# Output weights centred in the norm's bank, and first maxima split between copied and direct tiles, in a six-stage attention kernel

**Profile.** One profiled execution on the slowest core, in us unless ns is written; L12 is line 12 of the kernel. 1 busy time (PEld: TensorE's weight loads), 2 busy tenths in 40 slices (PEclk: granted clock), 3 DMA queues, 4 the chain that ended last, 5 costly groups with the idle time before them and its releaser, 6 DMA issues.

```text
span 1025.5 us, 16449 instructions
## 1 busy us (share of the span) xinstructions
PE 934.7 (91%) x5558; PEld 556.4 (54%) x5558; DVE 692.4 (68%) x1083; ACT 589.8 (58%) x1165; POOL 411.5 (40%) x263
## 2 busy tenths in 40 slices
PE   6789999997799999999887978999999999998776
PEld 3345555552255555555444535776776777765444
DVE  3799889986977887775036626857857857842352
ACT  3577868764477777778745754454454454443354
POOL 3697657643101111100010110775775775764000
PEclk9899999996699999999998995999999999999998
DMA  2467687847365544541030002110100110000000
GB/s 68 156 232 271 221 275 233 311 158 221 78 193 134 141 110 117 133 101 46 2 99 1 1 1 61 57 30 32 55 29 32 55 29 7 23 1 0 1 1 17
DMA packets 54006, 95.67 MB, mean 93 GB/s; under 512 B 12001, under 2 KB 36481, under 8 KB 53810
## 3 DMA queue, kind: packets, MB, share of 16 engines
q1 hardware_dynamic: 48002, 71.79, 24.2%
q10 hardware_dynamic: 5936, 23.00, 6.2%
HBM read 78.01 MB, written 16.68 MB: 92 GB/s over the span
## 4 chain that ended last, share of the span: by engine, by line
PE 60%; DVE 7%; ACT 6%; issue 4%; POOL 2%; DMA 1%; POOLq 0%; ACTq 0%; DVEq 0%
PE ps L1469 11%; PE ps L1492 10%; PE ps L871 8%; PE ps L898 7%; PE ps L840 6%; PE ps L1436 4%; PE ps L931 3%; DVE arena L1016 2%; PE ps L1238 2%; ACT arena L1335 2%; PE ps L1449 2%; POOL arena L1581 1%; PE ps L1510 1%; DVE arena L1284 1%; PE ps L880 1%
## 5 line engine op out<-in xcount | busy, mean ns | idle before, releaser
L1581 POOL TENSOR_TENSOR arena<-arena 128x800 f32<-128x800 f32 x96 | 184.8, 1925 | 113.2 <-ACT arena L1553 112.4
L957 ACT ACTIVATE arena<-ps 128x400 f32<-128x400 f32 (+1 forms) x384 | 167.2, 503 | 60.0 <-PE ps L898 57.1
L996 DVE TENSOR_REDUCE arena<-ps 128x1 f32<-128x512 f32 (+3 forms) x273 | 162.2, 652 | 39.5 <-PE ps L840 36.4
L1553 ACT ACTIVATE arena<-arena 128x400 f32<-128x400 f32 x192 | 101.0, 536 | 133.6 <-DVE arena L1615 133.4
L1615 DVE TENSOR_TENSOR arena<-ps,arena 128x400 f32<-128x400 f32 x192 | 106.4, 568 | 88.5 <-PE ps L1492 88.5
L1469 PE MATMUL ps<-arena 128*128 128x400 f32 (+1 forms) x384 | 150.6, 501 | 0.4 <-issue 0.4
L582 POOL TENSOR_TENSOR arena<-arena 128x800 f32<-128x800 f32 x63 | 118.2, 1893 | 37.8 <-DVE arena L692 20.0
L840 PE MATMUL ps<-arena 128*128 128x512 bf16 (+3 forms) x312 | 122.6, 403 | 7.2 <-DVE arena L969 3.2
L692 DVE TENSOR_TENSOR_SCAN arena<-ps,arena 128x400 f32<-128x400 f32 x128 | 119.6, 977 | 11.6 <-ACT ps L448 5.1
L898 PE MATMUL ps<-arena 97*128 97x200 bf16 (+1 forms) x768 | 116.9, 251 | 0.0
L313 PE MATMUL ps<-arena,weights_mamba 128*128 128x400 f32 x256 | 96.3, 499 | 0.0
(11 more groups left out here) (211 smaller groups left out, 1332.8 us busy)
## 6 DMA issues: line engine op xcount, KB each, us to landing
arena<-b_rows SPq DMA_DIRECT2D x64, 400.0 KB, 4.2
arena<-k_parts SPq DMA_DIRECT2D x48, 192.0 KB, 4.0
k_parts<-arena ACTq DMA_DIRECT2D x8, 1083.0 KB, 6.9
arena<-k_parts SPq DMA_DIRECT2D x48, 169.0 KB, 3.5
v_rows<-arena ACTq DMA_DIRECT2D x8, 816.0 KB, 10.8
arena<-v_rows SPq DMA_DIRECT2D x8, 816.0 KB, 6.5
ctxT<-ctx_t ACTq DMA_DIRECT2D x8, 722.0 KB, 9.6
ctxT<-ctx_t SPq DMA_DIRECT2D x8, 722.0 KB, 4.2
```

The costliest lines, as they stand in the source:

```text
L957: nc.scalar.activation(PT[kt % 2][0:n, g * HT:(g + 1) * HT], PS[0:n, QK_BANKS[g], 0:HT], ACT.Exp).then_inc(exp_done, 1)
L996: nc.vector.tensor_reduce(MX[0:m, t, c:c + 1], PS[0:m, max_bank(unit), 0:KC[c][1]], X_AXIS, ALU.max).then_inc(mx_read, 1)
L1581: nc.gpsimd.tensor_tensor(DS[0:n, :], PT5[kt % 2][0:n, :], (ZERO if kt == 0 else DS)[0:n, :], ALU.add).then_inc(ds5, 1)
```

**Starting point.**

| what | us |
|---|---|
| time, median of 3 runs (1026.41 to 1029.2) | 1027.82 |
| the profiled execution's own time | 1027.33 |
| its span | 1025.5 |
| TensorE busy with matmuls in the span | 934.7 (91%) |
| VectorE busy | 692.4 (68%) |
| ScalarE busy | 589.8 (58%) |
| GpSimd busy | 411.5 (40%) |
| first maxima, first cross attention: first scan starts, last reduction starts | 246.51, 270.71 |
| first maxima, second cross attention: the same | 621.77, 634.75 |
| norm 2: first square of a half, then last multiply, start | 517.89, 521.80 |
| norm 3: the same | 528.00, 531.78 |
| norm 7: last square, then last multiply, start | 1019.64, 1022.56 |

**Computes.**

```python
x = _layernorm(x + _L0_attn_ref(x, ...))             # Mamba, both directions
x = _layernorm(x + _L0_xattn_ref(x, ctx, ctx, ...))  # 16 heads of 8, softmax over 1444 keys
x = _layernorm(x + _L0_ffn_ref(x, ...))              # real(ifft(fft(x) @ w)) + bias
x = _layernorm(x + _L1_attn_ref(x, ...))             # 16 heads, 4 of keys and values
x = _layernorm(x + _L1_xattn_ref(x, ctx, ...))       # 8 heads of 64
x = _layernorm(x + _L1_ffn_ref(x, ...))              # inner norm, experts, 8 heads, 2*x
# _layernorm: (v - mean(v)) * rsqrt(var(v) + eps) * w + b
# softmax of a cross attention: scores, minus their maximum, exp, over their sum
```

**Patch.** The output weights of the Mamba, cross attention and expert sublayers have their row means subtracted on the chip (a sum on VectorE, the rest on GpSimd); the Fourier constants are centred on the host and the centring matrix is added to the Fourier matrix. `residual` and VectorE's additions go. TensorE writes the centred input and bias into the bank of the norm, and the output product is accumulated onto it. In the first maxima some tiles (9 of 13, and 5 of 7) are copied whole to bf16 by ScalarE and folded by VectorE, the others are reduced by VectorE straight from the bank. The eight matmuls of the second weight product of the second cross attention stand among its first maxima.

```diff
+        def dve_mean(name, w, n):
+            i = WEIGHTS.index(name)
+            if i > 0:
+                nc.vector.wait_ge(centred, i)
+            nc.vector.tensor_reduce(MEAN[0:w.shape[0], 0:n], w, X_AXIS, ALU.add).then_inc(mean_made, 1)
+        def pool_centre(name, w, n):
...
+            nc.gpsimd.tensor_scalar(MEAN[0:parts, 0:n], MEAN[0:parts, 0:n], 1.0 / D, None, ALU.mult).then_inc(mean_made, 1)
...
+            nc.gpsimd.tensor_tensor(w, w, MEAN[0:parts, 0:n].unsqueeze(2).broadcast_to([parts, n, 128]), ALU.subtract).then_inc(centred, 1)
...
+        def pe_residual(k, src, *columns, times=1):
+            for j in range(2):
+                for i in range(times):
+                    nc.tensor.matmul(PS[:, ln_bank(k) + j, 0:HT], wts["centring"], half(src, j), start=(i == 0), stop=False, skip_group_check=True)
+                for c in columns:
+                    nc.tensor.matmul(PS[:, ln_bank(k) + j, 0:HT], wts["centring"], c.broadcast_to([128, HT]), start=False, stop=False, skip_group_check=True)
...
-        def dve_residual(k, bias, bank=4):
...
+        class First:
...
+            def pe(self, kind, k, t, c, queries, keys):
+                at, n = KC[c]
+                m = self.rows(t)
+                if kind == 0 and k >= 3:
+                    nc.tensor.wait_ge(self.copied, k - 2)
+                if kind == 1 and k >= 2:
+                    nc.tensor.wait_ge(self.read, k - 1)
+                nc.tensor.matmul(PS[0:m, self.bank(kind, k), 0:n], queries[:, t * 128:t * 128 + m], keys[:, at:at + n], start=True, stop=True).then_inc(self.scored, 1)
+            def act(self):
...
+                    nc.scalar.activation(self.WHOLE[t % 3][:, at:at + n], PS[:, self.bank(0, k), 0:n], ACT.Copy).then_inc(self.copied, 1)
+            def dve_direct(self, k):
...
+                nc.vector.tensor_reduce(self.MX[0:m, t, c:c + 1], PS[0:m, self.bank(1, k), 0:KC[c][1]], X_AXIS, ALU.max).then_inc(self.read, 1)
+            def dve_fold(self, t):
...
+                nc.vector.tensor_tensor(self.ONCE, self.WHOLE[t % 3][:, 0:724], self.WHOLE[t % 3][:, 720:1444], ALU.max).then_inc(self.once, 1)
...
+                nc.vector.tensor_tensor(self.TWICE, self.ONCE[:, 0:364], self.ONCE[:, 360:724], ALU.max).then_inc(self.twice, 1)
...
+                nc.vector.tensor_tensor(self.THRICE, self.TWICE[:, 0:184], self.TWICE[:, 180:364], ALU.max).then_inc(self.thrice, 1)
...
+                nc.vector.tensor_reduce(self.MXC[:, t:t + 1], self.THRICE, X_AXIS, ALU.max, negate=True).then_inc(self.done, 1)
+            def dve(self, lead, read):
+                for k in range(lead):
+                    self.dve_direct(k)
+                for i in range(max(self.folded, len(self.direct) - lead)):
+                    if i < self.folded:
+                        self.dve_fold(i)
+                    if lead + i < len(self.direct):
+                        self.dve_direct(lead + i)
...
         def pe_xattn0():
-            for i in range(4):
-                m = nc.tensor.matmul(PS[:, 6, 0:1], wts["l0_wo"][:, i, :], wts["l0_bv"][:, i:i + 1], start=(i == 0), stop=(i == 3))
-            m.then_inc(bo_mm, 1)
...
             pe_mt(0)
+            pe_centred(nc.tensor, "l0_wo")
+            for i in range(4):
+                m = nc.tensor.matmul(PS[:, 6, 0:1], wts["l0_wo"][:, i, :], wts["l0_bv"][:, i:i + 1], start=(i == 0), stop=(i == 3))
+            m.then_inc(bo_mm, 1)
...
             denominators(B - 1)
+            pe_residual(2, X[1], BO2)
+            pe_fourier_matrix()
             pe_out(ACC0, wts["l0_wo"], accn_ready, B + 1, 4)
...
         def dve_xattn0_clears():
...
+            nc.vector.wait_ge(ld["l0x"], 16)
+            dve_mean("l0_wo", wts["l0_wo"], 4)
...
+            nc.vector.tensor_tensor(MIX, PS[:, 6, 0:128], wts["centring"], ALU.add).then_inc(ft_ev, 1)
+        def pe_fourier_bias():
...
+            for i, unit in enumerate(FIRST5.units):
+                FIRST5.pe(*unit, QH5[0], CTH[0])
+                if 10 <= i < 18:
+                    pe_product5(1, (i - 10,))
...
         def pe_experts_out():
+            pe_residual(7, X[1], times=2)
...
-        def dve_twice_x():
-        def dve_experts_residual():
...
             pe_xattn0()
-            pe_ln(2, Z, z_ready, 2)
-            pe_fourier_matrix()
+            pe_fourier_bias()
+            pe_var(2)
             pe_fourier()
-            pe_ln(3, Z, z_ready, 4)
+            pe_var(3)
             pe_small(gqa)
+            pe_residual(4, X[1], wts["g_bo"][:, 0:1])
```

More of the change, by code:

```diff
@@ L814, in loads_until, with __init__, bank @@
             return (b - u) * (n // 2) + n
[L816 to L822, removed]
+        class First:
+            def __init__(self, name, spare, tiles, folded, tile_rows, mx, mxc, scored):
+                self.tiles, self.folded, self.rows, self.MX, self.MXC, self.scored = tiles, folded, tile_rows, mx, mxc, scored
+                kinds = ([(t, c) for t in range(folded) for c in range(3)], [(t, c) for t in range(folded, tiles) for c in range(3)])
+                order = sorted(((k + 0.5) / len(units), kind, k) for kind, units in enumerate(kinds) for k in range(len(units)))
+                self.units = [(kind, k, *kinds[kind][k]) for _, kind, k in order]
+                self.place = {(kind, k): i for i, (_, kind, k) in enumerate(order)}
+                self.direct = kinds[1]
+                self.copied, self.read, self.once, self.twice, self.thrice, self.done = (
+                    sem(f"{name}_{n}") for n in ("copied", "read", "folded_once", "folded_twice", "folded_thrice", "maximum"))
+                words = S // 2
+                self.WHOLE = [spare[:, i * words:(i + 1) * words].bitcast(BF16) for i in range(3)]
+                self.ONCE = spare[:, 3 * words:3 * words + 362].bitcast(BF16)
+                self.TWICE = spare[:, 3 * words + 362:3 * words + 544].bitcast(BF16)
+                self.THRICE = spare[:, 3 * words + 544:3 * words + 636].bitcast(BF16)
+            def bank(self, kind, k):
+                return k % 3 if kind == 0 else 3 + k % 2
+            def pe(self, kind, k, t, c, queries, keys):
[7 more added lines that the diff above has]
+            def act(self):
+                for k in range(3 * self.folded):
+                    t, c = k // 3, k % 3
+                    at, n = KC[c]
+                    nc.scalar.wait_ge(self.scored, self.place[0, k] + 1)
+                    if c == 0 and t >= 3:
+                        nc.scalar.wait_ge(self.once, t - 2)
+                    nc.scalar.activation(self.WHOLE[t % 3][:, at:at + n], PS[:, self.bank(0, k), 0:n], ACT.Copy).then_inc(self.copied, 1)
+            def dve_direct(self, k):
+                t, c = self.direct[k]
+                m = self.rows(t)
+                nc.vector.wait_ge(self.scored, self.place[1, k] + 1)
+                nc.vector.tensor_reduce(self.MX[0:m, t, c:c + 1], PS[0:m, self.bank(1, k), 0:KC[c][1]], X_AXIS, ALU.max).then_inc(self.read, 1)
+            def dve_fold(self, t):
+                nc.vector.wait_ge(self.copied, 3 * t + 3)
+                if t >= 1:
+                    nc.vector.wait_ge(self.twice, t)
+                nc.vector.tensor_tensor(self.ONCE, self.WHOLE[t % 3][:, 0:724], self.WHOLE[t % 3][:, 720:1444], ALU.max).then_inc(self.once, 1)
+                nc.vector.wait_ge(self.once, t + 1)
+                if t >= 1:
+                    nc.vector.wait_ge(self.thrice, t)
+                nc.vector.tensor_tensor(self.TWICE, self.ONCE[:, 0:364], self.ONCE[:, 360:724], ALU.max).then_inc(self.twice, 1)
+                nc.vector.wait_ge(self.twice, t + 1)
+                if t >= 1:
+                    nc.vector.wait_ge(self.done, t)
+                nc.vector.tensor_tensor(self.THRICE, self.TWICE[:, 0:184], self.TWICE[:, 180:364], ALU.max).then_inc(self.thrice, 1)
+                nc.vector.wait_ge(self.thrice, t + 1)
+                nc.vector.tensor_reduce(self.MXC[:, t:t + 1], self.THRICE, X_AXIS, ALU.max, negate=True).then_inc(self.done, 1)
[7 more added lines that the diff above has]
+                        self.dve_direct(lead + i)
+                nc.vector.wait_ge(self.read, len(self.direct))
+                nc.vector.tensor_reduce(self.MXC[:, self.folded:self.tiles], self.MX[:, self.folded:self.tiles, :], X_AXIS, ALU.max, negate=True).then_inc(self.done, 1)
+                nc.vector.wait_ge(self.done, self.folded + 1)
+                nc.vector.sem_inc(read, 3 * self.tiles)
@@ L825, in pe_max, with tile_rows @@
+        def tile_rows(t):
+            return 128 if t < TILES - 1 else TLAST
+        FIRST = First("first0", spare, TILES, 9, tile_rows, MX, MXC, mx_mm)
+        def pe_max(unit, u, b):
             t, c = unit // 3, unit % 3
@@ L830, in pe_max @@
                 nc.tensor.wait_ge(qm_ready, b + 1)
[L831 to L840, removed]
+            nc.tensor.wait_ge(mx_read, b * MAXU + unit + (1 if unit in (DEN_SLOT, DEN_SLOT + 1) else 0))
+            if unit == 1:
```

(34 more changed lines are left out.)

155 lines of the change are left out of this document (65 added, 90 removed).

**Predicted.** Nothing was taken to run beside the path: VectorE bounds both first maxima, and engines wait in turn between the loops. Terms summed to minus 9 us, unplaced waits took back 1: 1020 us, 8 in 10 between 1015.5 and 1027.

**After the run.** Run time stayed within half a per cent, down by 0.44%.

The kernel after takes 1024.67 us (median of 20 runs, 1016.77 to 1030.48); the kernel before, run beside it, 1028.67 us (20 runs, 1024.53 to 1032.07). The ratio is 0.9956 with a 95% interval of 0.9939 to 0.9972: faster by 4.5 us, between 2.9 and 6.3 (the medians differ by 4.0). The profiled execution took 1023.18 us, against 1027.33 before.

The account below looks back on a forecast made before the run.

Parts of the forecast that it names:

- The step that failed: First maxima of the first cross attention: 13 tiles fall from 24.3 to 21 us, if bf16 maxima get the doubled rate.
- The price of a folded tile: First maxima: VectorE's bf16 maxima and reduction take 1.55 us a tile with waits at the doubled rate, 2.3 at the single.
- the risk: Strongest way to the other side: bf16 maxima at single rate, both maxima stages longer, about 1029 us; slower had 0.09.
- its premise: Both first maxima: nothing runs beside the path and VectorE is nearly never idle; ScalarE's copies, about 16 us, stay hidden.
- The second first maxima: Second cross attention: the stage, with its 3.78 us weight product moved into it, ends 2.2 us earlier.
- Before norm 1 and behind the transpose: Costs around the first maxima: extra sum before norm 1 about 0.7 us, bias product behind the transpose 1 us.
- Norms 2 and 3: Shorter chain without VectorE's addition and later centring; norm 3 loses residual and matrix work: together minus 3.4 us.
- The start of the output product: Norm 2: residual, bias and Fourier matrix need 4.7 us in a 2.27 us gap, so the product starts 2.4 us later.
- Norm 5: Norm after the second cross attention: the idle gap ahead hides the residual matmuls, minus 1.6 us.
- Norm 7: Norm after the experts' attention, with eight more small matmuls: plus 0.3 us.
- Norm 4: Norm between the small attention and the second cross attention's queries: minus 0.5 us.
- The norm part as a whole: Norms 2 and 3 minus 3.4 us, norm 4 0.5, norm 5 1.6; against them 0.3, 0.7 and 1.

**Why the prediction was right in part, and where it missed.**

The main cause of the outcome: the whole gain comes from the norms, and the gain forecast for the maxima was eaten by a wait that the forecast did not have. With the norm part alone the kernel took 1022.48 us, 0.996 (0.9937 to 0.9983) of the kernel before; the whole change has 0.9956. In the first maxima, two of the operations with which VectorE folds a copied tile (the maximum of its one half and its other) waited until a GpSimd product of 2.87 us ended, and took 3.27 and 2.41 us instead of 0.35 and 0.53. With the first of these GpSimd products cut into short pieces and the second put behind the maxima, the stage fell from 27.67 to 23.54 us and the kernel took 1019.2 us, 0.9922 (0.9894 to 0.995).

The total. 1020.0 us was forecast, 7.8 below the time before, in a range of 1015.5 to 1027. The time lies in the range, but only 4.5 us below (2.9 to 6.3), a little over half of the move. Without these waits the fall was 8.0 us (5.1 to 10.9), which is what the forecast had for a change without them; as its terms were off both ways, that agreement is partly luck.

The step that failed: the first maxima were to shorten from 24.3 to 21 us, 3.3 us less. They grew by 2.17 us. The price of a folded tile, which the forecast saw as the risk, was right: 724, 364 and 184 bf16 columns take 0.53, 0.35 and 0.25 us and the reduction 0.34, in all 1.50 us from the first fold to the next instruction (253.53 to 255.03), against an estimate of 1.55. From 364 to 724 columns the time grows by 0.18 us, 0.49 ns a column, where an fp32 addition of 800 columns takes 0.99 us, over 1.2 ns a column. The Trainium skill says in "VectorE: DVE Perf Modes", section "Mode 2×_1P — pack two bf16 into one 32-bit read", that two packed bf16 values go through per cycle, also with two tensors as sources; that a bf16 column costs less than half of an fp32 one here agrees.

What failed in that step is its premise, that nothing runs beside the path where the change acts: it counted VectorE's own time, and GpSimd's query product runs beside it. The scans that ran beside the same product in the kernel before showed no wait: they read one of their sources from the bank, and three took 1.76 us with or without it. But the trace of before did show the two engines meet, 3 us ahead of the scans: a GpSimd subtraction that started 0.11 us after a VectorE product with both sources in SBUF took 3.17 us, where its other operations of that shape take 1.70 to 1.93 on average. Without the folds' two waits the stage is 1.96 us shorter, still not 3.3; VectorE then waits 1.20, 0.51 and 0.49 us for matmuls ahead of the first three reductions. The scans had the first of these waits too (1.18 us); the other two, 1.0 us, are new, and the sum of tiles does not hold them.

The second first maxima, with the 3.78 us weight product moved into it, was to end 2.2 us earlier; it came 1.51 earlier, 2.03 in the kernel with only the new maxima. GpSimd has no product there, and no fold waits. The mechanism held, but the size did not hold still: over five executions the stage with folds took 17.19 to 19.89 us, against 19.64 to 19.69 in three with scans, and in the longest of them one of the weight product's eight matmuls took 0.80 us instead of 0.48.

Before norm 1 and behind the transpose, 0.7 and 1 us were to be given back. VectorE's sum of the output weights takes 0.66 us and norm 1 is 0.58 longer; the bias product takes 1.71 us and costs 1.47. A third term was not forecast: the query projection took 3.04 us at a granted clock of 0.50, where the kernel before had 2.19 at 0.70, which gives the +0.85 of this stretch. The bias matmuls no longer stand ahead of it, and TensorE is idle for 3.57 us there instead of 1.93. Whether this is a price of the change is not settled: the projection took 2.94 to 3.04 us in four of five executions with the new norms and 1.61 to 2.19 in three with the old, but in the fifth, with GpSimd's products out of the way, it followed the same 3.57 us of idle and took 1.89 us at 0.80.

Norms 2 and 3 were to gain 3.4 us and gained 5.33; they take 21.01 to 21.02 us in every execution with the new norms. The start of the output product came as forecast, 2.24 us later against 2.4. The chain behind it was mis-sized: from the start of the product to the end of norm 2 it is 2.11 us shorter, and norm 3 is 5.46 shorter. Part is that the product itself takes 5.54 us instead of 7.34, where it follows matmuls and no longer an idle gap of 2.27 us; no run tests that for this norm alone. And the forecast did not follow the gain onward. The small attention behind norm 3 got 2.08 us longer, and was longer in all five executions with the new norms (69.67 to 71.40 us) than in all three with the old (68.65 to 69.02): a weight product in it needs a load that is issued when norm 2 ends, and with norm 3 so much shorter it waited for that load in four of the five, by 0.48 to 1.84 us. So of the 5.33 us about 3.3 were left in this execution, near the forecast 3.4, by two errors that cancel.

Norm 5 was to gain 1.6 and gained 3.36; 1.7 of it is its output product at 11.01 us instead of 12.71, which also appeared without any change to the norms, so it is not shown to be the change's. Against the 16.22 us of the kernel with only the new maxima, norm 5 and its product gain 1.7 us, as forecast. Norm 7 was to lose 0.3 and gained 1.57, but only in this execution: the four others with the new norms had 13.60 to 13.69 us against 13.74 before. The output product took 3.74 us in all five instead of 5.63. In the kernel before with three discarded matmuls ahead of that product it took 3.71, so these 1.9 us are what matmuls ahead of it give; the forecast had counted the matmuls and not what they do for the product behind them. The same matmuls start the product 2.35 us later here, at a granted clock of 1.00, and 3.8 to 3.9 in the four others, at 0.76 to 0.77, so that next to nothing is left there. Norm 4 was to gain 0.5 and lost 0.28, with its residual matmuls at a clock of 0.56; with the norm part alone they ran at 1.00, and the norm was 12.20 us instead of 14.44. Three of the five executions have this, two have 14.72 and 14.82.

The norm part as a whole was forecast at 3.5 us of gain (3.4, 0.5 and 1.6, less 0.3, 0.7 and 1), and measured 4.1 (1.7 to 6.5) alone. Its terms are off in both directions, so that the sum holds is in part luck: what norm 3 gained above the forecast came back in the small attention, and the clock adds or takes 2.5 us at norm 4 and 1.5 at norm 7.

What stays open: the new maxima without the new norms made the kernel 3.6 us slower (1.5 to 5.7), while their two stages sum to +0.14 us. The rest lay in stretches whose code they do not touch, above all in the experts' attention (+3.57 us), where the kernel before with seven discarded matmuls added ahead of norms 5 and 7 had +1.59. One trace of each can't say what a typical execution has in these places; that of the norm part alone was the fastest of its 12 runs, 1016.12 us.

**What to carry to other kernels.**

Before VectorE work is recast into operations with two sources in SBUF, look at what GpSimd runs in that stretch and for how long each instruction runs: the price of one operation was right here to 0.05 us a tile, and two waits of 2.9 and 1.9 us took the gain away. Cutting one long GpSimd instruction into short ones and moving the other behind the stretch gave 4.13 us back. When a stage gets shorter, look for loads that were issued ahead of it and are needed behind it: norm 3 lost 5.46 us, and a load that had been hidden by it became the next wait, of up to 1.84 us. And where a chain waits on TensorE after an idle gap, price both the product behind the gap and the matmuls put into it at both clocks: at norm 7 the product got 1.9 us shorter and started 2.35 us later in one execution and 3.8 to 3.9 in four.

**What the runs showed of the hardware.**

Beside a long GpSimd instruction that reads SBUF, a VectorE operation with both sources in SBUF waited for its end: it ended 0.2 to 0.4 us after that instruction (252.36 after 252.15, 270.39 after 269.99, 253.40 after 253.20), whether GpSimd's had two sources (2.87 us) or one (a copy of 1.52 us). A fold beside GpSimd's clearing of a tile, which only writes, took its usual 0.53 us. VectorE's reductions and scans from the bank showed no delay. The Trainium skill states it in "SBUF — State Buffer", section "Who interferes with whom": a VectorE instruction with two inputs in SBUF contends with a GpSimd instruction that reads SBUF, not with one that only writes it; these cases agree. The same section of the Trainium skill says that issue order decides which of the two waits, and that the one that waits is blocked wholly. The blocking of the long cases is as measured. Of the order, the traces show both: GpSimd's subtraction of 3.17 us started 0.11 us after VectorE's product and was the long one, but in three of the five stalls of folds (two each in the kernel after and in the one with only the new maxima, one beside the copy) the fold's recorded start is 0.19 to 0.27 us ahead of GpSimd's, and the fold was the one that waited. Beside GpSimd's pieces of 0.4 and 0.6 us, which followed each other without a gap, the folds lost at most 0.13 us each, and some lost nothing (0.53 us for 724 columns). So waiting for a whole instruction is shown for the long ones alone, and why the short ones cost so little is not resolved by these traces.

TensorE's granted clock changed the length of stretches by microseconds at several places of this kernel. The product of norm 7 took 3.71 to 3.74 us in the six executions with matmuls right ahead of it, and 5.63 and 6.86 in two with an idle gap of 1.51 us. The granted clock around it was 1.00 in the kernel after, the upper of the two levels (2.4 GHz), and 0.80 and 0.72 with the gap, means of both levels. But matmuls ahead of a product are no pledge: the same residual and bias matmuls ahead of norm 4 started 0.67 us apart in one execution and 1.33 in another, and the stretch of those ahead of norm 7's product had 1.00 in one execution of five and 0.76 to 0.77 in four. Executions of one kernel spread from 1016.77 to 1030.48 us, so a term of 2 us that rests on one trace is not yet a term of the kernel.
